# A two-hop masked propagation on eight cores: packed masks kept on chip instead of sent to DRAM, and the x and h0 rows loaded last

### What does this kernel compute?

```python
h = maximum(layernorm(x), 0)
e = leaky_relu(h @ a[:F] + (h @ a[F:]).T, 0.2)
U = softmax(where(adj > 0, e, -9e15), axis=1)
rowsum = sum(U * 0.5 * U, axis=1)
feat = shrink(k * h + U @ h - h * rowsum, 1e-6)       # first hop
pu = U @ feat                                         # second hop
odd = c0 * (feat - c3 * pu) + (1 - c0) * h0
out = x + c1 * (pu + (feat - c3 * pu) * rowsum) + (1 - c1) * odd
```

### What was edited?

The 20 packed masks get homes: 16 stay in regions of on-chip memory that are idle by then (the last tiles of `w2`, `um`, the upper halves of `f1row`, a new tile `kept`, the four slots of `pk`, parts of `h_own` whose features are done). Four (`STORED`) still go to DRAM, since their slot is used again, and come back into one free ring slot, all issued together after the last chunk. The rows of x and h0 for all groups are loaded in two pairs of transfers into two further free ring slots, after the last chunk; GpSimd adds them for seven groups (`add_rows`) just ahead of the last `features`, and no longer in `combine`; the eighth group's are added in VectorE's `combine` as before. The unpacked masks have six places (the three other ring slots, `m1`, `m2`, `cmp`) instead of four, and the first three can be filled before the last chunk's matmuls are done. No load stands between the output stores in the queue.

```diff
-UM_SLOTS = 4
+UM_SLOTS = 6
...
-STORES = PACKS[:-1]
-LOAD_SLOTS = PK_SLOTS - 1
+HOMES = [("w2", 0), ("um", 0), ("um", 1), ("um", 2), ("um", 3), ("f1row", 0), ("f1row", 1), ("kept", 0), ("kept", 1),
+         ("pk", 0), ("pk", 1), ("h", 0), ("pk", 2), ("pk", 3), ("pk", 0), ("pk", 1), ("h", 1), ("pk", 2), ("pk", 3), ("h", 2)]
+STORED = [n for n, home in enumerate(HOMES) if home in HOMES[n + 1:]]
 BATCHES = [(r, g) for gs in (range(CPO - 1), range(CPO - 1, CPO)) for r in range(2) for g in gs]
-BATCHES += [(r, g) for r, g in sorted(STORES) if r >= 2]
-BATCHES += PACKS[-1:]
+BATCHES += [(r, g) for r, g in sorted(PACKS) if r >= 2]
...
+LAST_SLOTS = [(2 * NCH1 - ADJ_SLOTS + i - 14) % ADJ_SLOTS for i in range(ADJ_SLOTS)]
...
+        landed = [adjb[:, LAST_SLOTS[0], i * (CH // 8):(i + 1) * (CH // 8)].bitcast(U32) for i in range(len(STORED))]
+        xh = adjb[:, LAST_SLOTS[1]:LAST_SLOTS[1] + 2, :].rearrange("p s (i t f) -> p s i t f", i=2, f=FO)
+        unpacked = [adjb[:, slot, :].bitcast(U8).rearrange("p (m x) -> p m x", m=4) for slot in LAST_SLOTS[3:]]
         unpacked += [v[:, :, :].rearrange("p s c -> p (s c)").rearrange("p (m x) -> p m x", m=4) for v in (m1, m2, cmp)]
...
# combine
-                eng.wait_ge(xh_in[r % 2], 32 * (r // 2 + 1))
-                then(eng.tensor_scalar(tb, xh[:, r % 2, 1, :, :], k0, None, ALU.mult))
-                then(eng.tensor_tensor(row, row, tb, ALU.add))
-                then(eng.tensor_tensor(row, row, xh[:, r % 2, 0, :, :], ALU.add))
+                if r == GROUPS - 1:
+                    eng.wait_ge(xh_in[1], 32)
+                    then(eng.tensor_scalar(tb, xh_of(r)[1], k0, None, ALU.mult))
+                    then(eng.tensor_tensor(row, row, tb, ALU.add))
+                    then(eng.tensor_tensor(row, row, xh_of(r)[0], ALU.add))
             else:
                 eng.wait_ge(*combined(r))
+                eng.wait_ge(S["rows_done"], min(r + 1, GROUPS - 1))
...
# SyncE
+            def load_packs():
+                sp.wait_ge(S["edge_done"], 2 * NCH1 - ADJ_SLOTS + 1)
+                for i, n in enumerate(STORED):
+                    r, g = PACKS[n]
+                    sp.wait_ge(pk_out[HOMES[n][1]], 16)
+                    sp.dma_start(landed[i], pk_dram[r, g]).then_inc(pk_in[i], 16)
+            def load_xh(s):
+                sp.wait_ge(S["edge_done"], 2 * NCH1 - ADJ_SLOTS + 2 + s)
                 for i, rows in enumerate((x_own, h0_own)):
-                    sp.dma_start(xh[:, r % 2, i, :, :], rows[:, r * UT:(r + 1) * UT, :]).then_inc(xh_in[r % 2], 16)
+                    sp.dma_start(xh[:, s, i, :, :], rows[:, s * OT // 2:(s + 1) * OT // 2, :]).then_inc(xh_in[s], 16)
...
-            for n in range(stored, len(STORES)):
-                store_pk(n)
-            r = 0
-            for k in range(len(BATCHES) - 1):
-                if k >= BATCHES.index((r, CPO - 1)) + PK_SLOTS + 1:
-                    store_out(r)
-                    r += 1
-                load_pk(k)
-            for r in range(r, GROUPS):
+            load_packs()
+            load_xh(0)
+            load_xh(1)
+            for r in range(GROUPS):
                 store_out(r)
...
# VectorE, pack
+                if kind == "h":
+                    dve.wait_ge(S["post_done"], OB + 2 * (i + 1))
...
# VectorE, unpack
                 if k >= UM_SLOTS:
                     dve.wait_ge(S["step_done"], steps_to(k - UM_SLOTS))
-                elif k > 0:
+                elif k >= 3:
                     dve.wait_ge(S["mm_done"], NCH1)
                     dve.wait_ge(S["pack_done"], len(PACKS))
+                else:
+                    dve.wait_ge(S["edge_done"], 2 * NCH1 - 2 + k)
...
# GpSimd
+            def add_rows(r):
+                n = 3 * r
+                row, tb = feat_own[:, r * UT:(r + 1) * UT, :], t2[:, 0:UT, :]
+                pool.wait_ge(xh_in[r // 4], 32)
+                pool.tensor_scalar(tb, xh_of(r)[1], k0, None, ALU.mult).then_inc(S["add_chain"], 1)
+                pool.wait_ge(S["add_chain"], n + 1)
+                pool.tensor_tensor(row, row, tb, ALU.add).then_inc(S["add_chain"], 1)
+                pool.wait_ge(S["add_chain"], n + 2)
+                pool.tensor_tensor(row, row, xh_of(r)[0], ALU.add).then_inc(S["add_chain"], 1)
+                pool.wait_ge(S["add_chain"], n + 3)
+                pool.sem_inc(S["rows_done"], 1)
...
             for b in range(OB, NB):
+                if b == NB - 1:
+                    for r in range(GROUPS - 1):
+                        add_rows(r)
                 features(b)
```

More of the change, by code:

```diff
@@ L90 @@
 PACKS = [(r, g - CPO) for r in range(GROUPS) for g in chunk_order(r) if g >= CPO and not known(r, 2 * (g - CPO) + 1)]
-STORES = PACKS[:-1]
-LOAD_SLOTS = PK_SLOTS - 1
+HOMES = [("w2", 0), ("um", 0), ("um", 1), ("um", 2), ("um", 3), ("f1row", 0), ("f1row", 1), ("kept", 0), ("kept", 1),
+         ("pk", 0), ("pk", 1), ("h", 0), ("pk", 2), ("pk", 3), ("pk", 0), ("pk", 1), ("h", 1), ("pk", 2), ("pk", 3), ("h", 2)]
+STORED = [n for n, home in enumerate(HOMES) if home in HOMES[n + 1:]]
 BATCHES = [(r, g) for gs in (range(CPO - 1), range(CPO - 1, CPO)) for r in range(2) for g in gs]
-BATCHES += [(r, g) for r, g in sorted(STORES) if r >= 2]
-BATCHES += PACKS[-1:]
+BATCHES += [(r, g) for r, g in sorted(PACKS) if r >= 2]
 STEPS = [(k, r, 2 * g + i) for k, (r, g) in enumerate(BATCHES) for i in range(2) if not known(r, 2 * g + i)]
 F_STEP = min(d for d, (k, r, rj) in enumerate(STEPS) if rj == GROUPS - 1)
-def batch_slot(k):
-    return k % LOAD_SLOTS if k < len(BATCHES) - 1 else (len(PACKS) - 1) % PK_SLOTS
+LAST_SLOTS = [(2 * NCH1 - ADJ_SLOTS + i - 14) % ADJ_SLOTS for i in range(ADJ_SLOTS)]
 def steps_to(k):
@@ L178, in stored_chunk @@
 def stored_chunk(n):
-    r, g = STORES[n]
+    r, g = PACKS[STORED[n]]
     return NCH2 + r * CPB_B + chunk_order(r).index(CPO + g)
@@ L246, in build_program @@
         feat_sum = sb("feat_sum", [P, IT, FO])
-        xh = sb("xh", [P, 2, 2, UT, FO])
+        kept = sb("kept", [P, 2, CH // 8], U32)
         ident = sb("ident", [P, P])
@@ L289, in build_program @@
         masks2 = [m2[:, 0, :], m2[:, 1, :], third[:, CH:2 * CH]]
-        unpacked = [um[:, :, :, :].rearrange("p s m x -> p (s m x)").rearrange("p (m x) -> p m x", m=4)]
+        homes = {("w2", 0): w2[:, T - UT:T, :, :].rearrange("p t s f -> p (t s f)").bitcast(U32)}
+        homes |= {("um", i): um[:, i // 2, i % 2 * 2:i % 2 * 2 + 2, :].rearrange("p m x -> p (m x)").bitcast(U32)
+                  for i in range(4)}
+        homes |= {("f1row", i): f1row[:, i, UR:IB].bitcast(U32) for i in range(2)}
+        homes |= {("kept", i): kept[:, i, :] for i in range(2)}
+        homes |= {("pk", i): pk[:, i, :, :].rearrange("p b x -> p (b x)") for i in range(PK_SLOTS)}
+        homes |= {("h", i): h_own[:, OT + 2 * UT * i:OT + 2 * UT * (i + 1), :].rearrange("p t f -> p (t f)").bitcast(U32)
+                  for i in range(3)}
+        landed = [adjb[:, LAST_SLOTS[0], i * (CH // 8):(i + 1) * (CH // 8)].bitcast(U32) for i in range(len(STORED))]
+        xh = adjb[:, LAST_SLOTS[1]:LAST_SLOTS[1] + 2, :].rearrange("p s (i t f) -> p s i t f", i=2, f=FO)
+        unpacked = [adjb[:, slot, :].bitcast(U8).rearrange("p (m x) -> p m x", m=4) for slot in LAST_SLOTS[3:]]
         unpacked += [v[:, :, :].rearrange("p s c -> p (s c)").rearrange("p (m x) -> p m x", m=4) for v in (m1, m2, cmp)]
@@ L296, in build_program @@
             post_chain post_done w2_done f_sum f_mean_done unpack_done step_done
-            taken_done added_done comb_chain v_comb_chain comb_done v_comb_done final_done v_final_done""".split()
+            taken_done added_done comb_chain v_comb_chain add_chain rows_done comb_done v_comb_done final_done v_final_done""".split()
         S = {n: sem(n) for n in names}
@@ L305, in build_program @@
         pk_out = [sem(f"pk_out{i}") for i in range(PK_SLOTS)]
-        pk_in = [sem(f"pk_in{i}") for i in range(PK_SLOTS)]
+        pk_in = [sem(f"pk_in{i}") for i in range(len(STORED))]
         xh_in = [sem(f"xh_in{i}") for i in range(2)]
@@ L331, in hop1_parts, with pack_words, xh_of @@
             return v[:, :, :, 0, :], v[:, :, :, 1, :]
+        def pack_words(n):
+            return homes[HOMES[n]] if n not in STORED else landed[STORED.index(n)]
+        def xh_of(r):
+            return [xh[:, r // 4, i, r % 4 * UT:(r % 4 + 1) * UT, :] for i in range(2)]
         def unit_bank(n):
@@ L435, in store_pk @@
             def store_pk(n):
[L436 to L453, removed]
+                r, g = PACKS[STORED[n]]
+                home = HOMES[STORED[n]]
+                sp.wait_ge(S["pack_done"], STORED[n] + 1)
+                sp.dma_start(pk_dram[r, g], homes[home]).then_inc(pk_out[home[1]], 16)
+            def load_packs():
[6 more added lines that the diff above has]
+                sp.wait_ge(S["edge_done"], 2 * NCH1 - ADJ_SLOTS + 2 + s)
                 for i, rows in enumerate((x_own, h0_own)):
```

(43 more changed lines are left out.)

### Where does the old version spend its time?

The page is one execution under the profiler, slowest core; times in us unless marked ns, Lnnn a source line. Parts: engine busy times, 40 slices in busy tenths (PEclk is TensorE's granted clock), DMA queues, the critical chain, the costliest instruction groups (busy, mean ns, idle before and its releaser), DMA issues.

```text
span 1049.9 us, 31313 instructions; the slowest of 8 cores (1038.9 to 1049.9 us)
## 1 busy us (share of the span) xinstructions
PE 823.5 (78%) x12525; PEld 806.6 (77%) x12525; DVE 861.6 (82%) x1349; ACT 755.9 (72%) x719; POOL 506.7 (48%) x619
## 2 busy tenths in 40 slices
PE   2966677758676766676879987979899999899783
PEld 2866677757666666675879987979899998899783
DVE  5998999797779678977999999798877978875556
ACT  4787899777867787778779887879787978830011
POOL 2440000880186018601858877684847584855500
PEclk9998899988889999898979999999999999999997
DMA  8997299999999999999999999999999999912021
GB/s 279 312 339 216 74 322 341 317 336 341 345 324 329 337 344 318 343 326 337 317 332 325 318 318 336 326 323 297 331 322 301 344 303 330 328 68 62 27 72 36
DMA packets 49479, 296.45 MB, mean 282 GB/s; under 512 B 5750, under 2 KB 8886, under 8 KB 15670
## 3 DMA queue, kind: packets, MB, share of 16 engines
q1 hardware_dynamic: 49334, 294.45, 85.4%
HBM read 288.36 MB, written 6.06 MB: 280 GB/s over the span
## 4 chain that ended last, share of the span: by engine, by line
DMA 36%; DVE 22%; ACT 15%; issue 12%; PE 11%; POOL 4%; DVEq 1%; SPq 0%; ACTq 0%; POOLq 0%
DMA adjb<-adj 34%; ACT edge L548 10%; DVE m L801 5%; DVE cmp L782 5%; DVE m L795 4%; PE acc L1021 3%; PE acc L1019 3%; PE acc L995 2%; PE acc L997 2%; ACT cmp L540 2%; DMA pk<-mask_scratch 1%; PE acc L968 1%; DVE h_own L801 1%; DVE h_own L795 1%; DVE um L718 1%
## 5 line engine op out<-in xcount | busy, mean ns | idle before, releaser
L1019 PE MATMUL acc<-w,m 128*128 128x132 f16 x3520 | 462.5, 229 | 157.7 <-DVE m L801 148.4
L548 ACT ACTIVATE edge<-adjb 128x2048 uint8<-128x2048 f32 x248 | 469.0, 1908 | 120.3 <-DMA adjb<-adj 120.0
L1019 PEld LDWEIGHTS acc<-w,m 128*128 128x128 fp8e4 x3520 | 364.9, 104 | 169.3 <-issue 169.1
L1021 PE MATMUL acc<-w,m 128*128 128x132 f16 x3520 | 462.8, 232 | 0.0
L1021 PEld LDWEIGHTS acc<-w,m 128*128 128x128 fp8e4 x3520 | 356.4, 101 | 0.0
L782 DVE TENSOR_SCALAR cmp<-f1row,nodes 128x512 uint8<-128x512 f32 (+1 forms) x512 | 353.6, 731 | 0.3 <-DVE small L814 0.2
L795 DVE SCALAR_TENSOR_TENSOR m<-cmp,edge 128x1024 uint32<-128x1024 uint32 x110 | 142.3, 1294 | 97.3 <-ACT edge L548 80.4
L540 ACT ACTIVATE cmp<-f1row,nodes 128x512 uint8<-128x512 f32 (+1 forms) x256 | 197.1, 822 | 24.1 <-DVE m L801 24.0
L1125 POOL TENSOR_TENSOR sums<-sums,low 128x528 f32<-128x528 f32 (+1 forms) x12 | 21.8, 1813 | 351.2 <-ACT low L616 351.2
L995 PE MATMUL acc<-w,m 128*128 128x128 f16 x1344 | 158.3, 222 | 9.4 <-issue 5.5
L997 PE MATMUL acc<-w,m 128*128 128x128 f16 x1344 | 158.3, 222 | 0.0
(11 more groups left out here) (184 smaller groups left out, 1138.0 us busy)
## 6 DMA issues: line engine op xcount, KB each, us to landing
adjb<-adj SPq DMA_DIRECT2D x248, 1024.0 KB, 16.9
w<-x SPq DMA_DIRECT2D x7, 1024.0 KB, 17.6
mask_scratch<-pk SPq DMA_DIRECT2D x19, 256.0 KB, 18.4
pk<-mask_scratch SPq DMA_DIRECT2D x19, 256.0 KB, 3.4
w<-adj SPq DMA_DIRECT2D x4, 1024.0 KB, 20.1
feat_own<-adj SPq DMA_DIRECT2D x2, 1024.0 KB, 26.8
pk<-adj SPq DMA_DIRECT2D x2, 1024.0 KB, 26.2
f1row<-f_scratch SPq DMA_DIRECT2D x4, 512.0 KB, 12.2
```

The lines of the kernel that those rows point to most:

```text
L548: act.activation(edge[:, c % 2, i % 2 * (CH // 2):(i % 2 + 1) * (CH // 2)], half_of(i), ACT.Relu, scale=CLASS_SCALE).then_inc(S["edge_done ...
L1019: pe.matmul(acc[:, i, 0:2 * W], masks1[mask_slot(c)][:, cs].bitcast(F8), w1[:, j, 0, :], start=first, stop=False, skip_group_check=True)
L1021: last = pe.matmul(acc[:, i, 2 * W:4 * W], masks2[mask_slot(c)][:, cs].bitcast(F8), w1[:, j, 1, :], start=False, stop=final, skip_group_ch ...
```

### What were the times without the change?

| | before |
|---|---|
| median of 3 runs | 1049.7 us (1048.9 to 1052.2) |
| the profiled execution's own time | 1051.5 us |
| its span on the slowest core | 1049.9 us (cores: 1038.9 to 1049.9) |
| busy: TensorE, VectorE, ScalarE, GpSimd | 78%, 82%, 72%, 48% |
| DMA moved, mean rate | 296.45 MB, 282 GB/s |
| mask stores, mask loads | 19 of 256 KB each way |
| last adjacency loads issued | near 910 us |

### What was expected?

Transfers were taken to bind first in the second half, and mask loads behind output stores to hold the tail. 1049.7 - 7 (transfers) - 14 (tail) + 1 (row additions) = 1029.7 us; predicted 1030, range 1019 to 1041.

### Faster or slower?

The edit saved 1.5% of the run time.

The changed kernel takes 1034.8 us (median of 4 runs, 1033.0 to 1036.8), the kernel before 1050.7 us (median of 4 runs, 1048.9 to 1052.2). The ratio is 0.985, with an interval from 0.9822 to 0.9878: 15.9 us faster. The time lies in the range that was forecast, 4.8 us above its likeliest value; the terms of the sum were all off, and partly cancelled.

A forecast was written before the change was run, and what follows sets the result against it.

The forecast's parts named there:

- The stream: Second half of the run: 6.0 MB fewer transfers, some 18 us, of which 7 us come through beside busy VectorE and TensorE.
- The tail behind the sum of features: After TensorE sums the last features: no mask loads behind output stores, masks on chip, six places; 14 us less.
- The shape of the end: Tail: TensorE ends near 1024 us; VectorE's last five combines take 4.7 us each, two behind it, closing near 1034 us.
- The price: Ahead of the last features: GpSimd's 21 row operations, 16 us, about fit its 15.6 us idle time; 1 us allowed.
- Late rows: Ahead of the last features: the arrival of the x and h0 rows, for which 1 us was allowed.
- The way to slower: GpSimd's 21 operations at 1.4 us, rows late, last features 18 us late, transfers' gain lost: 1054 us; chance of slower 0.04.

### Why was the prediction right in its time, and wrong in its terms?

The main cause of the gain of 15.9 us is the traffic that left the stream of adjacency chunks. The eight own blocks took 459.8 us before and 447.0 us after. With the 15 mask stores and three quarters of the row loads put back they took 457.7 us, beside 444.4 us on the same chip for a kernel without them, and the whole change was then worth 0.23% instead of 1.5%. Of the tail's own gain of 11.9 us three quarters went into a new wait of 9.2 us ahead of it.

**The stream, forecast -7, measured -12.8 us.** The mechanism, DMA-bound own blocks, was right; the term was mis-sized. (The count was off too: 15 stores leave, not sixteen, 3.93 MB.) The forecast took VectorE's room from a window of 40 us from 560 us on, TensorE's from one at 720 us, and gave the last blocks to TensorE entirely. The rows were read rightly, but on their core these windows lie in the second own block and mostly in the fifth, and these two hardly changed: the second gained 1.4 us, the fifth lost 0.8. The third and fourth gained 2.6 and 4.1 us, the sixth and seventh 2.3 and 2.4. The first gained nothing (58.5 us before, 58.7 after); VectorE was busy 55.7 of its 58.3 us on one core before:

```profile
493.10:551.40 58.30, 47.11 (x726) 46.53 (x727) 55.72 (x65) 45.50 (x45) 40.40 (x40) 0.85 0.99 326
```

The gain does not follow the stores block by block: four masks of the first block and four of the second are no longer stored, but only one of the third and one of the fourth. And single blocks are known only to some 2 us: the fourth took 53.5 to 56.2 us in four kernels with the changed kernel's traffic. The median adjacency half landed about 18 us after its issue with the traffic and about 11 us after it without. A block alternates between chunks with much and with little TensorE work, which would let transfers bind in the light ones even where the average is nearly full; that is a reading of the code, and no run here tests it. With the stores alone back, 8 to 10.6 us were lost again beside two kernels of the same chip. No wait of SyncE's queue but that for a free ring slot stands in the own blocks, before or after, so it is the transfers and not a blocked queue. GpSimd's lighter combines had no part: with their three operations back the own blocks took 444.4 us.

The Trainium skill, on its page "Trainium Kernel Development and Optimization", section "Key Constraints", says that transfers issued from the queues of SyncE, ScalarE and GpSimd all run on the same 16 DMA engines and interleave. Here all come from SyncE's queue, so no run shows the interleaving of queues; the trace agrees that loads and stores share what moves them: with 15 stores of 256 KB put back, for which nothing in the stream waits, the median adjacency half landed 18.0 us after its issue instead of 10.7.

**The tail behind the sum of features, forecast -14, measured -11.9 us.** The step that mask loads stood behind output stores in SyncE's queue was right, and it is the whole of this gain: in the kernel before, with nothing changed but the order, all output stores after all mask loads, the tail took 57.0 us instead of 68.7, and the kernel took 0.9875 of its time, close to the 0.985 of the whole change. The forecast also counted on masks staying on chip and on six places. Neither was needed there: the loads with three slots kept up once nothing stood ahead of them, and with four places the tail took the same 56.8 us. The end was forecast 57.5 us behind the sum of features and came 59.0 us behind it on the slowest core. The shape of the end was right: VectorE's last five combines ran one behind the other from 1010.5 us, 4.4 to 5.1 us from start to start where 4.7 was forecast, and the last two from 1024.4 us, as TensorE ended at 1024.7 (1024 was forecast, though from a sum of features that came 2.3 us later).

**The price, forecast +1, measured +9.2 us.** This step failed: that the 21 operations of `add_rows` fit into GpSimd's idle time. They took 23.1 us (928.0 to 951.1 us), not 16, and the room was 14.5 us, as the kernel without the additions shows, not 15.6 and three operations more. The larger part of the miss is the scaling by k0: it was priced at 0.4 us, from another scaling of that shape with constants, and takes 1.22 us in the mean. That other scaling took 0.40 us once and 1.18 us once in the last 145 us of the kernel before. The scaling by k0 took 0.92 us in the changed kernel with VectorE idle and mostly 1.37 to 1.43 us beside a busy VectorE, so even at its best it is more than twice its price. The right row was at hand in the trace of the kernel before, where this very operation took 1.36 us in the mean on core 0, 1.44 on core 2 and 1.65 on core 5:

```profile
L381 POOL TENSOR_SCALAR t<-xh,small 128x256 f32<-128x256 f32 x7 | 9.5, 1358 | 1.7 <-POOL feat_own L379 1.7
```

Then GpSimd was still busy when the last sums came out, at 941.7 us; the last features began at 951.5, and TensorE stood still 11.6 us for them instead of 3.3. With the additions left out the last features started 0.5 us behind the last sums, and the kernel took 1029.8 us beside 1039.0 for one of the same chip that had them. Late rows, for which the forecast had allowed its 1 us, cost nothing: the first addition followed the last combine after 0.3 us.

**The way to slower** was named as late features by 18 us and a stream without gain. Half of its first part came, 9 us; the second did not.

**The sum.** 7 + 14 - 1 = 20 us were forecast, 12.8 + 11.9 - 9.2 and small terms = 15.3 us measured in the traces. Twice an error was made in favour of the kernel and once against it, and the time came within 5 us of the forecast by that: without the 5.8 us that the stream gave beyond its term it would have been about 1041 us, the upper end of the range.

What stays open: how the stream's 12.8 us divide between stores and row loads. On one chip 8.2 us separated the kernel with the stores back (454.7) from the kernel before (462.9), while the row loads, at three quarters of their bytes and on another chip, added 3.0, and beside the 459.8 us of the kernel before's own trace only 2.1 us are open. Open, too, is why the third and fourth blocks gained most.

The Trainium skill, on its page "GPSIMD Engine Reference", section "4.1 Engine selection", advises VectorE for elementwise work and puts GpSimd at about half its speed for operations with two inputs. The trace agrees for the additions: 0.73 us on GpSimd, 0.43 us on VectorE for the same shape, 1.7 times as long. VectorE stood idle 5.8 us during the additions and 22.8 us (955.6 to 978.4 us) during the last features; the additions were not tried there.

### What carries over to other kernels?

Before transfers are taken away, look at the order in which the queue issues them: a load behind a store that waits for a result is as late as that result, and a reordering of three lines returned here what the new homes for the masks did in the tail. Work that is moved into an engine's idle time has to be priced by the row of that very operation, with its kind of operands, and against the length of the gap after the rest has become faster; here it filled the gap and ran 9 us over, on the one path that had no slack. In a DMA-bound stream, the idle time of the busiest engine in one or two short windows says little of what bytes are worth: here the two windows lay in blocks that changed by 1.4 us and less, and the stream gained 12.8 us where they had suggested 7. And times from two chips should be compared through a kernel that ran on both, or not at all: here the kernel before differed by 6.5 us between them.

### What did the runs show of the hardware?

GpSimd's scaling of 128x256 f32 numbers by a value read from on-chip memory took 1.22 us in the mean of seven (0.92 us where VectorE was idle, mostly 1.37 to 1.43 us where it was busy), nearly the same on every core, while a scaling of that shape with two constants took 0.40 us a little later in the same trace, with VectorE idle:

```profile
L1170 POOL TENSOR_SCALAR t<-t 128x256 f32<-128x256 f32 x1 | 0.4, 400 | 0.2 <-POOL t L1168 0.2
```

The scaling with a value from memory took 0.36 us on VectorE. The two operations on GpSimd differ in their arithmetic too (a product, and a minimum with a maximum), so that it is the operand's kind that costs is not shown. The second is not cheap everywhere either: it took 1.18 us in four of the eight own blocks, beside a busy VectorE. The 14 additions that follow these scalings took 0.73 us with VectorE idle and, but for two of 0.87 and 0.99 us, beside a busy VectorE as well.
